# Attention in jobs of 256 queries with three score buffers, head pairs in another order, LayerNorm on GpSimd

**Profile.** The page is one execution under the profiler, slowest core; times in us unless marked ns, Lnnn a source line. Parts: engine busy times, 40 slices in busy tenths (PEclk is TensorE's granted clock), DMA queues, the critical chain, the costliest instruction groups (busy, mean ns, idle before and its releaser), DMA issues.

```text
span 1851.7 us, 44342 instructions; the slowest of 8 cores (1842.9 to 1851.7 us)
## 1 busy us (share of the span) xinstructions
PE 1500.5 (81%) x16354; PEld 973.7 (53%) x16354; DVE 654.2 (35%) x1174; ACT 1380.2 (75%) x1993; POOL 190.3 (10%) x334
## 2 busy tenths in 40 slices
PE   1444759998988888888888888787899999999961
PEld 0222424545454444444544444444588888888841
DVE  2333324231211111101001000000047999999977
ACT  3344426777778888887888899999768888888852
POOL 0000000000000000000000000000013442433431
PEclk9766779999999999999999999989999999999976
DMA  8224362211001000000000000000101343333433
GB/s 199 68 76 107 57 123 64 47 26 34 19 13 30 7 13 7 13 7 13 7 8 13 7 7 13 8 13 7 51 9 35 104 138 100 107 113 99 133 103 125
DMA packets 55164, 98.44 MB, mean 53 GB/s; under 512 B 3632, under 2 KB 36656, under 8 KB 54576
## 3 DMA queue, kind: packets, MB, share of 16 engines
q1 hardware_dynamic: 52800, 84.47, 15.1%
q0 software_dynamic: 2160, 11.14, 3.9%
HBM read 73.18 MB, written 33.55 MB: 58 GB/s over the span
## 4 chain that ended last, share of the span: by engine, by line
PE 38%; ACT 31%; issue 10%; DVE 9%; DVEq 7%; DMA 3%; ACTq 1%; SPq 0%
ACT PB L729 26%; PE PS L504 10%; PE PS L527 7%; PE PS L546 6%; PE PS L568 5%; PE PS L582 5%; PE PS L515 3%; DMA s_s<-SST 2%; DVEq L1041 2%; ACT XB L719 1%; DVE TY L1079 1%; ACT TY L829 1%; PE PS L594 1%; DVEq L1078 1%; DVEq L1067 1%
## 5 line engine op out<-in xcount | busy, mean ns | idle before, releaser
L729 ACT ACTIVATE PB<-PS 128x1024 bf16<-128x1024 f32 (+1 forms) x992 | 916.6, 1041 | 252.6 <-PE PS L527 242.7
L527 PE MATMUL PS<-QT,KT 64*128 64x512 bf16 x1944 | 409.8, 391 | 124.6 <-ACT PB L729 122.3
L546 PE MATMUL PS<-VB,PB 128*128 128x66 bf16 x7776 | 423.2, 196 | 44.8 <-DVE SST L974 43.0
L546 PEld LDWEIGHTS PS<-VB,PB 128*128 128x128 bf16 x7776 | 299.4, 98 | 295.2 <-issue 295.2
L527 PEld LDWEIGHTS PS<-QT,KT 64*128 64x128 bf16 x1944 | 114.2, 93 | 240.9 <-issue 221.5
L504 PE MATMUL PS<-XB,WP 128*128 128x512 bf16 x800 | 211.0, 414 | 1.7
L582 PE MATMUL PS<-H,W 128*128 128x256 bf16 x1536 | 189.7, 279 | 21.1 <-ACT H L773 19.8
L568 PE MATMUL PS<-XB,W 128*128 128x256 bf16 x1536 | 204.5, 272 | 0.0
L582 PEld LDWEIGHTS PS<-H,W 128*128 128x128 bf16 x1536 | 150.8, 100 | 49.7 <-issue 26.8
L970 DVE TENSOR_REDUCE den<-PS 128x4 f32<-128x8 f32 x128 | 20.9, 163 | 389.4 <-PE PS L546 370.7
L568 PEld LDWEIGHTS PS<-XB,W 128*128 128x128 bf16 x1536 | 148.9, 98 | 16.9
(11 more groups left out here) (99 smaller groups left out, 1374.3 us busy)
## 6 DMA issues: line engine op xcount, KB each, us to landing
XT<-x SPq DMA_DIRECT2D x32, 512.0 KB, 5.3
s_s<-SST SPq DMA_DIRECT2D x64, 256.0 KB, 2.3
XF<-x SPq DMA_DIRECT2D x32, 512.0 KB, 4.3
SF<-s_s SPq DMA_DIRECT2D x32, 512.0 KB, 5.5
out<-Y SPq DMA_DIRECT2D x32, 512.0 KB, 6.4
WP<-wp POOLq DMA_DIRECT2D x8, 768.0 KB, 8.4
W<-w POOLq DMA_DIRECT2D x1, 2048.0 KB, 22.7
W<-w POOLq DMA_DIRECT2D x1, 1024.0 KB, 28.5
```

The source lines that it names most:

```text
L527: i = TE.matmul(BANK[2 * (g % 2) + b], KT[p % 2][hh * 64:(hh + 1) * 64, nt * 128:(nt + 1) * 128], QT[p % 2][hh * 64:(hh + 1) * 64, c * 512 ...
L546: i = TE.matmul(ob(hh)[:, j * VW:(j + 1) * VW], PB[g % NPB][:, b * 512 + j * 128:b * 512 + (j + 1) * 128], vbv[p % 2][:, nt, hh, :], start ...
L729: SE.activation(out=PB[g % NPB][:, 0:n], in_=PS[:, 1024 * (g % 2):1024 * (g % 2) + n], func=AF.Exp, bias=-MARGIN, scale=1.0 / 32.0).then_i ...
```

**Timings so far.**

| what | before |
|---|---|
| median of three executions | 1852.97 us (1850.8 to 1942.47) |
| profiled execution, time and span | 1853.26 us, 1851.7 us |
| TensorE busy | 1500.5 us (81%) |
| ScalarE busy | 1380.2 us (75%) |
| VectorE, GpSimd busy | 654.2 us (35%), 190.3 us (10%) |
| exponentials, L729 | 992, 916.6 us busy, 252.6 us idle before them, 242.7 of it ended by the scores |
| scores, L527 | 1944, 409.8 us |
| values, L546 | 7776, 423.2 us |
| K and Q projections, L504 | 800, 211.0 us |

**Reference program.**

```python
xn = layernorm(x)                                   # x: 8 x 4096 x 1024, one batch element per core
k, q, v = split(xn @ W_kqv.T)                       # 16 heads of 64
score = q @ k.T / 32 + slope[h] * (n - s)           # slope[h] = 2 ** (-(h + 1) / 2)
s = softmax(score) @ v
# g: three cycles of a coupling network (1024 -> 1024 -> 512 -> 256 -> 1) on xn, gated by a network on mean(xn)
out = x + s * silu(g)
```

**Patch.** A job is now one head pair and 256 queries; a group is up to four blocks of 128 keys by 256 queries, so an exponential still has at most 1024 columns. After the normalization there are three score buffers of two banks each, and TensorE's list goes: scores of two groups, then values of the two groups before those, with pieces of projection units between jobs. All values of a job go into one bank, which VectorE copies out whole; the division follows from that copy, once per 512 queries. K, Q and V units share the one bank that is left. The order of head pairs is 3 (while rows come in), 4, then 5, 2 and 0 chunk by chunk, then 6 and 1, then 7; the small pairs have K, V and Q buffers of their own. The inverse deviation is a power on GpSimd, which also normalizes 28 of the 32 row tiles; ScalarE keeps the first four. The network stage is the same.

```diff
+NXT, NXN, NPB, NST, NWP, NQR = 6, 8, 4, 3, 3, 4
+NORM_ACT = 4
+WORDER = [3, 4, 5, 2, 0, 6, 1, 7]
...
+def split(blocks):
+    a = [x for x in blocks if x[0] == 0]
+    b = [x for x in blocks if x[0] == 1]
+    k = len(a)
+    out = []
+    pairs = [(a[i], b[len(b) - k + i]) for i in range(k)]
+    rest = b[:len(b) - k]
+    while len(pairs) >= 2:
+        (a0, b0), (a1, b1) = pairs[0], pairs[1]
+        pairs = pairs[2:]
+        out.append([(*a0, 0), (*b0, 2), (*a1, 1), (*b1, 3)])
+    if pairs:
+        a0, b0 = pairs[0]
+        out.append([(*a0, 1), (*b0, 2)] + [(*r, q) for r, q in zip(rest[:1], (3,))])
+        rest = rest[1:]
+    for i in range(0, len(rest), 4):
+        out.append([(*r, q) for q, r in enumerate(rest[i:i + 4])])
+    return out
...
+    def emit(self, item):
+        self.pe.append(item)
+        kind = item[0]
+        if kind == "T":
+            self.act.append(item)
+        elif kind == "G":
+            self.dve.append(item)
+        elif item[2] == item[3] - 1:
+            u = item[1]
             self.uidx[u] = len(self.units)
             self.units.append(u)
-            self.dve.append(u)
-
-    def add_group(self, g):
-
+            self.dve.append(("U", u))
+            self.pair_units[u[1]] = self.uidx[u]
+            if u[0] == "Q" and u[1] in SMALL:
+                self.qring.append(u)
+
...
+    def values(self, upto, fill=()):
+        fill = list(fill)
+        while self.n_av <= min(upto, len(self.groups) - 1):
+            g = self.n_av
+            if self.groups[g][5]:
+                for item in fill:
+                    self.emit(item)
+                fill = []
+            self.pe.append(("AV", g))
+            self.n_av += 1
+            if self.groups[g][6]:
+                p, c, half = self.groups[g][:3]
+                self.dve.append(("A", self.groups[g][4]))
+                if half == 1:
+                    self.dve.append(("O", (p, c)))
+        for item in fill:
+            self.emit(item)
+
+    def rounds(self, descs, units):
+        todo = self.flat(units)
+        n = (len(descs) + 1) // 2
+        done = 0
+        for r in range(n):
+            for d in descs[2 * r:2 * r + 2]:
+                self.score(d, self.turn % 3)
+                self.turn += 1
+            want = len(todo) * (r + 1) // n
+            self.values(len(self.groups) - 4, todo[done:want])
+            done = want
 
...
+        for s in range(2):
+            self.dve.append(("stats", s))
+        for li in range(NORM_ACT):
+            self.act.append(("N", li))
+        ready = []
+        made = 0
+        for k in range(NC):
+            c = CH[k]
+            prev = CH[k - 1] if k else None
+            old = [] if k == 0 else self.k_units(4, prev) + [("Q", 4, prev)]
+            items = []
+            for j in range(4):
+                items.append(("T", 4 * k + j))
+                if k + 1 < NC and j % 2 == 0:
+                    items.append(("stats", 2 * k + 2 + j // 2))
+                if j < len(old):
+                    items += self.flat([old[j]])
+            items.append(("G", k))
+            items += self.flat(self.k_units(3, c) + [("Q", 3, c)])
+            n = 0 if k < 3 else 2 if k < 5 else 1
+            descs = [d for m in range(made, made + n) for d in self.step_groups(3, CH[m])]
+            made += n
+            done = 0
+            for i, item in enumerate(items):
+                if item[0] == "stats":
+                    self.dve.append(item)
+                else:
+                    self.emit(item)
+                want = len(descs) * (i + 1) // len(items)
+                while done < want:
+                    self.score(descs[done], len(self.groups) % 2)
+                    self.values(len(self.groups) - 3)
+                    done += 1
+        self.turn = 2
+        last = CH[-1]
+        descs = [d for m in range(made, NC) for d in self.step_groups(3, CH[m])]
+        self.rounds(descs, self.k_units(4, last) + [("Q", 4, last)])
+        every = [[u for c in CH for u in self.k_units(p, c) + [("Q", p, c)]] for p in range(NP)]
+
+        descs = [d for c in CH for d in self.step_groups(4, c)]
+        self.rounds(descs, every[5] + [u for p in (2, 0) for c in CH[:2] for u in self.k_units(p, c)]
+                    + [("Q", 2, CH[0]), ("Q", 0, CH[0])])
+
+        descs, fill = [], []
+        for i, c in enumerate(CH):
+            for p in (5, 2, 0):
+                descs += self.step_groups(p, c)
+            if i + 1 < NC:
+                fill += [("Q", 2, CH[i + 1]), ("Q", 0, CH[i + 1])]
+            fill += every[6][3 * i:3 * i + 3]
+        self.rounds(descs, fill)
+
+        descs, fill = [], self.k_units(1, CH[0]) + [("Q", 1, CH[0])]
+        for i, c in enumerate(CH):
+            for p in (6, 1):
+                descs += self.step_groups(p, c)
+            if i + 1 < NC:
+                fill.append(("Q", 1, CH[i + 1]))
+            fill += every[7][3 * i:3 * i + 3]
+        self.rounds(descs, fill)
+
+        descs = [d for c in CH for d in self.step_groups(7, c)]
+        self.rounds(descs, [])
+        self.values(len(self.groups) - 1)
...
+        def rstd(s):
+            GP.wait_ge(vStat, s + 1)
+            mv = mvs[:, 4 * (s % 2):4 * (s % 2) + 4].rearrange("p (t k) -> p t k", k=2)
+            GP.tensor_scalar(out=pw[:, 0:2], in0=mv[:, :, 1], scalar1=epsc, scalar2=0.0,
+                             op0=AOP.add, op1=AOP.add)
+            GP.tensor_scalar(out=pw[:, 2:4], in0=mv[:, :, 0], scalar1=-1.0, scalar2=0.0,
+                             op0=AOP.mult, op1=AOP.add).then_inc(gPow, 1)
+            GP.wait_ge(gPow, 3 * s + 1)
+            GP.tensor_tensor(out=rcol[:, 2 * s:2 * s + 2], in0=pw[:, 0:2], in1=pw[:, 4:6],
+                             op=AOP.pow).then_inc(gPow, 1)
+            GP.wait_ge(gPow, 3 * s + 2)
+            GP.tensor_tensor(out=nmr[:, 2 * s:2 * s + 2], in0=pw[:, 2:4], in1=rcol[:, 2 * s:2 * s + 2],
+                             op=AOP.mult).then_inc(gPow, 1)
+            GP.wait_ge(gPow, 3 * s + 3)
+
+        weights(3)
+        GP.wait_ge(sConst, 32)
+        GP.wait_ge(gInit, 1)
+        for s in range(NT // 2):
+            rstd(s)
+            if 2 * s < NORM_ACT:
+                GP.tensor_copy(out=lnz[:, s:s + 1], in_=nmr[:, 2 * s:2 * s + 1]).then_inc(gRstd, 1)
+            else:
+                for li in (2 * s, 2 * s + 1):
+                    if li >= NXN:
+                        GP.wait_ge(tT, li - NXN + 1)
+                        GP.wait_ge(tG, (li - NXN) // 4 + 1)
+                    GP.tensor_scalar(out=XN[li % NXN][:], in0=XT[li % NXT][:], scalar1=rcol[:, li:li + 1],
+                                     scalar2=nmr[:, li:li + 1], op0=AOP.mult, op1=AOP.add).then_inc(gNorm, 1)
+            if s == 1:
+                weights(4)
+            if s == 2:
+                GP.wait_ge(sTab, 32)
+                denominators(3)
+                denominators(4)
+            if s == 11:
+                weights(5)
...
+                (what, p, c), part, n_part = op[1:]
+                w = WP[WSLOT[p]].rearrange("p (f j) -> p f j", j=384)
+                if part == 0:
+                    if P.uidx[op[1]] >= 1:
+                        TE.wait_ge(vU, P.uidx[op[1]])
+                    TE.wait_ge(sWP[WSLOT[p]], 16 * load_no(p))
...
+                if is_first and half == 0:
+                    TE.wait_ge(vU, 1 + max(P.uidx[("Q", p, c)],
+                                           max(P.uidx[u] for cc in CH for u in P.k_units(p, cc))))
+                if P.before[g] is not None:
+                    TE.wait_ge(aE, P.before[g] + 1)
+                elif P.slot[g] == 2:
+                    TE.wait_ge(aT, NT)
+                    TE.wait_ge(vGs, NC)
+                q = q_at(p, c)
+                for hh, nt, b in blocks:
+                    i = TE.matmul(PS[:, 1024 * P.slot[g] + 256 * b:1024 * P.slot[g] + 256 * (b + 1)],
+                                  k_at(p, nt, nt + 1)[hh * 64:(hh + 1) * 64, :],
+                                  q[hh * 64:(hh + 1) * 64, half * 256:(half + 1) * 256],
                                   start=True, stop=True)
                 i.then_inc(tS, 1)
             else:
                 g = op[1]
-                p, c, blocks = G[g]
+                p, c, half, blocks, job, is_first, is_last = G[g]
...
+                if is_first:
+                    TE.wait_ge(gWhl, whl_no[p] + 1)
+                    if job >= 1:
+                        TE.wait_ge(vA, job)
+                opened = not is_first
+                for n, (hh, nt, b) in enumerate(blocks):
+                    for j in range(2):
+                        i = TE.matmul(BANK[6][:, (2 * j + hh) * VW:(2 * j + hh + 1) * VW],
+                                      PB[g % NPB][:, b * 256 + j * 128:b * 256 + (j + 1) * 128],
+                                      v_at(p, nt, nt + 1)[:, 0, hh, :],
+                                      start=not opened, stop=(is_last and n == len(blocks) - 1),
```

(143 more changed lines are left out.)

266 lines of the change are left out of this document (107 added, 159 removed).

**Estimate beforehand.** Ahead of the network stage ScalarE's exponentials bind, TensorE slightly where filling is densest. First stage 190 us, remaining exponentials 870 and slowdowns 70 end attention near 1130; with 505 for the network stage, 1635 us, range 1580 to 1715.

**After the run.** Run time went down by 11.7%.

The changed kernel takes 1636.52 us (median of four executions) against 1852.26 us before: 0.8833 of the time, 95% interval 0.8813 to 0.8853. The execution that was profiled took 1637.9 us and has a span of 1636.4 us.

The account below looks back on a forecast made before the run.

Parts of the forecast that it names:

- its first half, the norms: Ahead of the network stage: the change takes the norms off ScalarE, for whose copies transposes wait; no separate price.
- two terms: Two parts of the sum: attention ending near 1130 us, and the network stage keeping its 505 us.
- ScalarE's exponentials as the floor, 0.93 us each: Ahead of the network stage: 992 exponentials at 0.93 us, with 30.5 us of copies, give a floor of about 940 us.
- 70 for what slows them: After the first stage: denser rounds, bank hand-overs between jobs and the small pairs cost some 70 us.
- The loss before lies early, where transposes wait for ScalarE: First 400 us of the kernel before: only 126 exponentials, 113.0 us of work, while transposes wait 104.7 us, mostly for ScalarE.
- The first stage takes about 190 us with most of pair 3 done: Start of the changed kernel: first stage about 190 us, with 7 of the 8 chunks of pair 3 done.
- Projections spread under exponentials, with three buffers of slack: From about 200 us on: projections lie under exponentials, with three buffers of slack; no separate price.
- A round of two groups with one piece costs TensorE about 2.0 us, so TensorE binds a little: Rounds filled with projections: 1.62 us plus a piece of some 0.43 makes about 2.0 on TensorE against ScalarE's 1.85.
- At pair 4, with two pieces: Densest filling, two projection pieces a round: TensorE, slightly, is the limit there instead of ScalarE.
- Attention ends near 1130 instead of 1345 us, the network stage keeps 505: Whole kernel: attention ends near 1130 us instead of 1345, and the network stage stays at 505 us.
- The way to a slower kernel: Scores don't overlap: 510 rounds of 2.4 us behind a first stage GpSimd stretches to 300; about 2035 us; slower: 0.02.

**Why the prediction was right.**

The forecast was 1635 us, and 1636.5 us were measured. The mechanism was right in its first half, the norms, and incomplete in its second: it credited the spreading of the projections and the three buffers, where the size of the pieces does more. That the sum came within 2 us is luck in part: two terms were about 20 us off in opposite ways, as told below.

The main cause of the 216 us is twofold. First, the norms leave ScalarE's in-order list: in the kernel before, with nothing else changed, the norms and the deviation on GpSimd take the time from 1851 to 1774 us, 77 us, and the transposes' wait for ScalarE's copies falls from 77.2 to 11.5 us. Second, the projection units are cut into quarters between the groups: in the changed kernel with two score buffers and one group at a time, whole units take 1745 us and quarters 1666, 79 us, and ScalarE's waits for scores go from 161.7 to 72.9 us. The first half was measured by itself in the kernel before; the second only with two buffers. Whole units with three buffers were not run, and the third buffer could cover part of what they cost, so how the 105 us of the quarters and the third buffer divide depends on which comes first. From the kernel before to the changed one, where one row changes several things at once:

| kernel | us |
|---|---|
| before | 1851 |
| and norms on GpSimd | 1774 |
| and the head pairs one after the other as 0, 4, 5, 6, 7, 3, 2, 1 | 1777 |
| jobs of 256 queries, in the changed kernel's order (pair 3 first, small pairs mixed in); two buffers, single groups, whole units | 1745 |
| and units in quarters | 1666 |
| and a third score buffer, with the values three groups behind instead of two | 1640 |
| and rounds of two groups (the changed kernel) | 1637 |

The steps of 3 us are not clear of the noise. Point by point:

- **ScalarE's exponentials as the floor, 0.93 us each.** Right as the floor, a little too high as a price. Behind the first 200 us the changed kernel runs 950 in 843.3 us, 0.89 us each, with 68 us of idle time before them; the forecast had 934 in 870 us, and 70 for what slows them. (At 0.93 us the floor that the forecast gives as 940 us comes to 953; nothing else rests on it.)
- **The loss before lies early, where transposes wait for ScalarE.** Right: by 400 us the changed kernel has done 231.8 us of exponentials where the kernel before had done 113.0, and that is 119 of the 216 us. About half of that is the norms': moved alone in the kernel before, they let it do 170.2 us of exponentials by then, 57 more. One chunk of the kernel before shows TensorE idle for 11.19 us while ScalarE waits for statistics, computes deviations and normalizes ahead of a copy that was due. The forecast gave the norms no price of their own. Their work is 34 us, but taken back in the changed kernel they cost 71 us, because what stands behind them in the list waits too.
- **The first stage takes about 190 us with most of pair 3 done.** About right: the last copy starts at 171.6 us, and 75 exponentials run in the first 200, where the forecast had 56 in 190. Running pair 3 there is worth some 12 us, not the 70.6 us of its exponentials: without them the copies end 39 us sooner.
- **Projections spread under exponentials, with three buffers of slack.** Right in effect, wrong in what does most of it. Another order of whole pairs does not do it: alone it takes the kernel before to 0.9981 of its time, and beside the norms from 0.9585 to 0.9586. With the units in quarters the third buffer does little: without it the kernel with single groups takes 1666 instead of 1640 us, 26 us. The size of the piece does more, 79 us. A unit of eight matmuls is 1.89 us, and in the trace ScalarE stands still for 1.26 us behind it; a quarter is 0.59 us, and the exponentials run on over it without a gap.
- **A round of two groups with one piece costs TensorE about 2.0 us, so TensorE binds a little.** Too high: the trace has such a round in 1.58 us. The forecast added the full length of each group, but the next one starts before the last has ended: eight scores take 0.61 us and sixteen values 0.67. At pair 4, with two pieces, a round does take 2.18 us and TensorE binds, as forecast.
- **Attention ends near 1130 instead of 1345 us, the network stage keeps 505.** Both ends were set 20 us late, 1109.8 and 1325.1 us measured, and the network stage is 526.6 us in both kernels. The 505 us came from a stage boundary read off slices of 46.3 us; the 1130 us were added up from 190, 870 and 70, where the trace, cut at 200 us, has 200, 843 and 68. These errors have nothing to do with each other, and that they cancel is luck.
- **The way to a slower kernel: scores of 256 columns that don't overlap, 2.4 us a round.** It didn't occur. Four of them take 0.39 us, as two of 512 columns did, and a normalization on GpSimd takes 1203 ns a tile, no longer than ScalarE's 1234. Its price was also added up too low: at 0.57 us a pair of scores, the four pairs of a round and two groups of values at 0.42 us make 3.1 us without any piece.

What is open: between the kernel before with norms on GpSimd (1774) and the kernel with jobs of 256 queries but whole units (1745) lie 29 us. They belong to the jobs of 256, the accumulator that is copied out whole, the mixing of small pairs into big ones, and pair 3 in the first stage together; no run parts them. The 12 us of the early scores are part of the sum, but were measured in the changed kernel and not at that step.

**What to carry to other kernels.**

Where one engine runs near its floor and another must slip work in between, look at the longest piece that is slipped in, not at the total: a piece that is longer than what the first engine has in hand can stop it each time, and cutting it up can be worth more than another buffer (79 us against 26 here). In a list that is worked off in order, the cost of an instruction is also all that stands behind it while it waits for its input (71 us for 34 us of norms here), so an operation whose input comes late belongs on an engine with nothing urgent behind it. And scores of two groups in a row want three buffers; with two, one at a time is better (1666 us against 1753).

**What was not expected of the hardware.**

Taking the third buffer away under rounds of two cost 117 us, but only 29.5 us with single groups: at the last pair, with nothing to fill, the round of two took 2.01 us instead of 1.83. A shortage that a finer alternation would have hidden becomes a wait in every round.

GpSimd does the normalization of a 128 x 1024 tile in 1203 ns and the power of two columns in 0.70 us. The Trainium skill's page "GPSIMD Engine Reference", section "Performance versus the Vector engine", keeps elementwise work on VectorE as the rule, with GpSimd 1.96 times as slow in an addition of two tensors. No run here shows that ratio: the normalization reads one tensor, and none was put on VectorE. Against ScalarE's 1234 ns the trace shows no loss, and with as much work on either engine it is the place behind nothing urgent that made the difference.
